# Beginning VectorE's repeated step at the gate's lower half in a software-pipelined graph network

**Trace summary.** The page is one execution under the profiler, slowest core; times in us unless marked ns, Lnnn a source line. Parts: engine busy times, 40 slices in busy tenths (PEclk is TensorE's granted clock), DMA queues, the critical chain, the costliest instruction groups (busy, mean ns, idle before and its releaser), DMA issues.

```text
span 576.9 us, 22889 instructions
## 1 busy us (share of the span) xinstructions
PE 558.2 (97%) x7972; PEld 488.5 (85%) x7972; DVE 481.3 (83%) x1790; ACT 508.1 (88%) x1450; POOL 346.5 (60%) x382
## 2 busy tenths in 40 slices
PE   7899999999999999999999999999999999999986
PEld 7777889988888988888988888988888998888775
DVE  5999989888888988888888888988888897777765
ACT  4899999999898998999899899999989999889971
POOL 1347396567755657766567766556766555753542
PEclk9999999999999999999999999999999999999999
DMA  7210111101111101111101121110111110111101
GB/s 243 63 39 11 50 57 56 51 10 58 57 55 55 54 4 52 55 55 55 55 21 34 55 55 55 55 35 19 55 55 56 56 54 8 37 57 39 39 20 37
DMA packets 28710, 28.45 MB, mean 49 GB/s; under 512 B 1776, under 2 KB 28528, under 8 KB 28656
## 3 DMA queue, kind: packets, MB, share of 16 engines
q1 hardware_dynamic: 28656, 27.73, 15.8%
HBM read 19.34 MB, written 8.39 MB: 48 GB/s over the span
## 4 chain that ended last, share of the span: by engine, by line
PE 83%; DVE 6%; ACT 5%; issue 4%; POOL 1%; DMA 0%; DVEq 0%; ACTq 0%; POOLq 0%
PE banks L1215 31%; PE banks L1208 13%; PE banks L1316 11%; PE banks L1328 9%; PE banks L1295 9%; PE banks L1230 5%; PE banks L1372 5%; ACT PT L472 2%; ACT PR L463 2%; DVE PR L743 2%; DVE bn L760 1%; DMA X<-in_x 0%; ACT GT L518 0%; DVE MN L743 0%; DVE mv L767 0%
## 5 line engine op out<-in xcount | busy, mean ns | idle before, releaser
L463 ACT ACTIVATE PR<-PR,MN 128x256 f32<-128x256 f32 x512 | 254.2, 508 | 5.4 <-DVE MN L743 5.4
L743 DVE CUSTOM_DVE_ANT_0 PR<-banks,mask 128x256 f32<-128x256 f32 x512 | 184.9, 420 | 12.8 <-PE banks L1295 12.3
L472 ACT ACTIVATE PT<-banks 128x1024 f32<-128x1024 f32 x128 | 128.3, 1025 | 2.1 <-PE banks L1316 1.9
L463 ACT ACTIVATION_READ_ACCUMULATOR PR<-PR,MN 128x1 f32 x512 | 102.2, 200 | 0.0
L336 POOL TENSOR_SCALAR ve<-mv 128x2 f32<-128x2 f32 x31 | 7.1, 228 | 149.0 <-DVE mv L767 149.0
L1316 PE MATMUL banks<-idn,PR 64*128 64x64 f32 x2048 | 82.5, 225 | 1.3 <-issue 1.3
L346 POOL TENSOR_SCALAR XN<-X,mv,rs 128x256 f32<-128x256 f32 x62 | 75.4, 1226 | 7.3 <-POOL rs L338 7.3
L1316 PEld LDWEIGHTS banks<-idn,PR 64*128 64x128 f32 x2048 | 71.9, 139 | 7.8 <-issue 2.5
L305 POOL TENSOR_SCALAR XN<-X,mv,rs 128x256 f32<-128x256 f32 x58 | 70.6, 1227 | 0.7 <-POOL rs L295 0.7
L1328 PE MATMUL banks<-PT,V 128*32 128x256 f32 x1024 | 68.5, 385 | 0.8 <-DVE MN L743 0.4
L1295 PEld LDWEIGHTS banks<-K,Q 32*128 32x128 f32 x1536 | 50.4, 184 | 20.8 <-ACT PT L472 7.8
(11 more groups left out here) (96 smaller groups left out, 1028.1 us busy)
## 6 DMA issues: line engine op xcount, KB each, us to landing
X<-in_x SPq DMA_DIRECT2D x32, 256.0 KB, 3.6
XB<-in_x SPq DMA_DIRECT2D x32, 256.0 KB, 2.9
out<-other_raw SPq DMA_DIRECT2D x31, 256.0 KB, 2.9
other_raw<-in_other_weights SPq DMA_DIRECT2D x1, 1024.0 KB, 7.4
qk_raw<-in_qk_weights SPq DMA_DIRECT2D x1, 512.0 KB, 3.9
adj_both<-in_adjacency SPq DMA_DIRECT2D x1, 512.0 KB, 4.6
rows<-in_bias_rows SPq DMA_DIRECT2D x1, 384.0 KB, 7.9
out<-other_raw SPq DMA_DIRECT2D x2, 128.0 KB, 1.9
```

Of the source, the lines that this page charges most:

```text
L463: last = act.activation(PR[p][:, h, t], PR[p][:, h, t], ACT.Exp, scale=-1.0, bias=MN[p][:, h, t:t + 1], accum_out=DEN[p][:, h, t:t + 1])
L472: act.activation(PT[p][:, u], T_ps[u].rearrange("p g h n -> p g (h n)"), ACT.Copy).then_inc(pt_ok, 1)
L743: last = dve.tensor_tensor_reduce(out=PR[p][:, h, t], in0=S_ps[h][:, t], in1=mask[:, t], scale=1.0, scalar=3e38, op0=ALU.add, op1=ALU.min, ...
```

**Timings so far.**

| | before |
|---|---|
| time, median of 3 runs | 578.91 us (578.86 to 578.94) |
| profiled execution: time, span | 578.73 us, 576.9 us |
| TensorE (PE) busy | 558.2 us, 97% |
| ScalarE (ACT) busy | 508.1 us, 88% |
| VectorE (DVE) busy | 481.3 us, 83% |
| GpSimd (POOL) busy | 346.5 us, 60% |
| share of PE in the chain that ended last | 83% |
| PE idle before score matmuls (L1295), by DVE MN | 3.3 us, 2.9 us |

**Task.**

```python
h = jnp.maximum(_layernorm(x), 0.0)
q, k, v = (split_heads(h @ W.T + b) for W, b in ((Wq, bq), (Wk, bk), (Wv, bv)))
scores = jnp.where(adj == 0, -jnp.inf, jnp.einsum('bhqd,bhkd->bhqk', q, k) * scale)
out = jnp.einsum('bhqk,bhkd->bhqd', jax.nn.softmax(scores, axis=-1), v)
x = x + out.transpose(0, 2, 1, 3).reshape(b, n, D_MODEL) @ Wo.T + bo
h = jnp.maximum(_layernorm(x), 0.0)              # the gate
mi = jnp.einsum('bkd,od->bko', h, Wi)
mj = jnp.einsum('bkd,od->bko', h, Wj)
x = x + deg[None, :, None] * (mi + b) + jnp.einsum('ij,bjo->bio', a, mj)
```

**Modification.** VectorE's step is cut at another place: it begins with `hidden_lo` and `statistics_1`, which ended the step before, with their offsets one lower so that each loop turn meets the same graphs in the same cyclic order. The opening loses one call of each and the closing gains one of each. At the end of the opening, `statistics_1(7)`, `hidden_lo(1)`, `copy_v(3)` becomes `copy_v(3)`, `hidden_lo(1)`, `statistics_1(7)`; elsewhere the order of VectorE's work is the same. No other engine's program is touched.

```diff
             def step(at):
+                run(hidden_lo, at(-6))
+                run(statistics_1, at(+0))
                 run(normalise, at(-5))
                 run(row_minima, at(-4), 4)
...
                 run(input_lo, at(-1))
                 run(copy_v, at(-3))
-                run(hidden_lo, at(-5))
-                run(statistics_1, at(+1))
 
             def opening():
...
                 run(input_lo, graph(5))
-                run(statistics_1, graph(7))
-                run(hidden_lo, graph(1))
                 run(copy_v, graph(3))
 
             def closing():
+                run(hidden_lo, graph(B - 7))
+                run(statistics_1, graph(B - 1))
                 run(normalise, graph(B - 6))
```

**After the run.** Change in run time: -0.37%.

| | before | after |
|---|---|---|
| time, median of 6 runs each | 578.89 us (578.86 to 579.57) | 576.88 us (576.58 to 577.39) |
| ratio after / before, 95% interval | | 0.9963 (0.9952 to 0.9973) |
| profiled execution: time, span | 578.73 us, 576.9 us | 576.82 us, 575.0 us |
| TensorE idle before score matmuls, by minima | 2.9 us, 9 times | 1.2 us, 2 times |

A forecast was written before the change was run, and what follows sets the result against it. The prediction took TensorE to bound the kernel in the loop; removing its 0.22 us wait in each of 9 turns saves 2.0 us, with the opening counted as nothing, giving 576.9 us, between 576.3 and 578.4 us.

The forecast's parts named there:

- The idle time is the loop boundary's: VectorE ahead of the normalisation: 0.44 us of "issue" in one step of two, waiting for no engine, read as the loop boundary.
- The gate's wait of 1.03 us covers 0.44 us, and the boundary becomes free: Ahead of the gate's lower half VectorE waits 1.03 us for ScalarE in both steps; the moved boundary's 0.44 us fits inside.
- the rest slack: Of the 0.44 us, 0.21 us reaches TensorE's score matmuls; the rest is slack, as VectorE waits 0.47 us for TensorE otherwise.
- 0.22 us in each of 9 turns, 2.0 us: TensorE's wait for row minima in the loop, 1.1 / 5 = 0.22 us a turn, should go: 2.0 us over 9 turns.
- The opening counts as nothing: End of the opening: values' copy ahead of the gate, first statistics behind it; counted as nothing, within half a microsecond either way.
- the loss of up to 2.5 us named as the strongest way to a slower kernel: Opening: graph 7's statistics behind a gate wait; 2.5 us lost against 2.0 won gives 579.4 us; slower overall had 0.06.

**Why the prediction came out, and which of its steps did not hold.**

**The cause of the gain.** VectorE's loop boundary stood directly behind the aggregates of the first statistics, two instructions of 0.25 us together that could not start before the statistics were done. Nothing long was executing to cover the loop's end and the register arithmetic behind it, and 0.44 us stuck out ahead of the normalisation once in two graphs. Four heads' row minima later that made TensorE, which is the bound, wait 0.21 to 0.31 us in eight of nine loop turns. With the boundary at its new place 0.24 of the 0.44 us are gone; so are TensorE's eight waits, and the kernel gained 2.06 us by the end of the loop. Two runs show it: with the boundary left at its new place and two memsets put ahead of the normalisation, so that the way from gate to normalisation was as long as before (2.28 us), the kernel took 578.82 us (before 578.89, after 576.88), and VectorE written out without any loop took 576.99 us.

**The idle time is the loop boundary's: held.** Without a loop it is gone, and the way from gate to normalisation is 1.73 us in both steps.

**The gate's wait of 1.03 us covers 0.44 us, and the boundary becomes free: this step failed.** 0.20 us stayed ahead of the normalisation, and what covers the rest is not the gate's wait. The profile has the control instructions of VectorE too, as DVEq. Those of L191 are the loop's: its count, its branch and the first instruction of the next turn. The first three lines are from before, at the boundary ahead of the normalisation of 275.57 us; the others are from after, at the boundary ahead of the gate of 272.53 us (ns of one, least, median and most; first and last start in us):

```profile
L191 DVEq ALU_OP  x1: 40/40/40, 274.9 to 274.9; - x1
L191 DVEq COMPARE_BRANCH  x1: 56/56/56, 275.0 to 275.0; - x1
L191 DVEq FUSED_REGOPS  x1: 63/63/63, 275.3 to 275.3; - x1
...
L191 DVEq ALU_OP  x1: 45/45/45, 270.3 to 270.3; - x1
L191 DVEq COMPARE_BRANCH  x1: 56/56/56, 270.4 to 270.4; - x1
L191 DVEq FUSED_REGOPS  x1: 63/63/63, 270.7 to 270.7; - x1
```

And VectorE's work around the second boundary, in after:

```profile
270.21 0.69 DVE L749 SCALAR_TENSOR_TENSOR HT<-banks,HT 128x512 fp32r<-128x512 f32 x1 [0.29 <-ACT HT L478]
270.82 0.68 DVE L852 TENSOR_TENSOR V<-banks,rows 128x512 f32<-128x512 f32 x1
272.53 0.76 DVE L883 SCALAR_TENSOR_TENSOR GT<-banks,GT 128x256 fp32r<-128x256 f32 x2 [1.03 <-ACT GT L518]
```

In before the loop's end ran from 274.93 to 275.34 us in the trace's finer times, and the aggregates were done at 275.13: 0.21 us stuck out. In after it ran from 270.32 to 270.73 us, under the 0.69 us of the input's lower half (HT); the values' copy (V) was queued behind. It was over before the gate's wait began at 271.50 us. It is so in all eight passages from one turn to the next.

What stayed are register instructions for the values that the normalisation waits on, three in after at the first step of a turn and none at the second. The first runs under the aggregates, the other two behind them, 0.09 us apart, and the normalisation starts 0.09 us after the last. From the end of the first to the start of the second 0.18 us pass, where 0.05 us pass between the others. By this trace's figures some 0.07 us would have stuck out without that pause (an estimate, 0.20 less 0.13 us). Its cause is open. With the boundary behind the gate it stands between the second and the third register instruction; with two memsets ahead of the gate it stands ahead of the aggregates, and then 0.07 us of idle time are left ahead of the normalisation.

That the gain was full in spite of the 0.20 us is partly luck. Only 0.21 to 0.31 of the 0.44 us had reached TensorE; the prediction called the rest slack, and what stayed happened to fit into it. Leaving out the boundary behind the other aggregates, which acts on TensorE by another path, ways from gate to normalisation of 2.01 and 1.73 us gave turns of 34.05 and 33.98 us, and ways of 2.26 to 2.29 us gave 34.26 to 34.38 us.

Program order was also too simple a picture for the cover. With the boundary one task later, behind the gate and its wait, the time was 577.21 us and no idle time showed at the boundary: the loop's end ran from 238.80 to 239.21 us, under the gate's own 0.76 us that began at 238.78, and not in the 1.02 us of waiting ahead of it. With a 0.27 us memset added directly ahead of the old boundary the way grew by only 0.03 us. VectorE's control instructions pass while work ahead of them is still executing. The Trainium skill, page "Advanced Engine Details and Errata", section "Sequencer Loop", has engine instructions pushed into a queue, and further ones read and queued while a control instruction executes; the Trainium skill's page "Perfetto Trace Analysis", section "DVE / Act Engine Instruction", has the sequencer take the next instruction as soon as the one before is in the wait queue. These two runs agree with both.

Why the cover ends at the aggregates can be read from the code: ahead of them stands a semaphore increment of its own that waits for the statistics. By "Perfetto Trace Analysis" of the Trainium skill, section "Sequencer-only Instruction", such an instruction waits in the sequencer itself, so nothing behind it can be queued meanwhile. The trace of before agrees: the statistics ended at 274.73 us, the increment executed at 274.77, the loop's count began at 274.93, and from 273.48 us to the increment there is no control instruction. No run here took the increment away.

**0.22 us in each of 9 turns, 2.0 us: right in the sum, not in its terms.** Eight turns gave 0.23 to 0.30 us each, 2.14 us together; the first gave nothing and lost 0.10 us. That the two misses nearly cancel is luck. Before the change the first turn had only 0.19 us of idle time ahead of the normalisation, as the loop's end had not been passed yet; after it has 0.43 us, as the pause between the first two register instructions is 0.41 us there and not 0.18, and TensorE waits 0.20 us.

**The opening counts as nothing: held.** In the written-out steps ahead of the loop VectorE's work on the gate starts 0.02 us earlier than before (119.05 and 119.07 us), so the loss of up to 2.5 us named as the strongest way to a slower kernel did not occur: the later statistics of graph 7 did not reach TensorE.

**What to carry to other kernels.**

A loop's boundary costs an engine what the work still executing ahead of it doesn't cover: here it cost nothing where it passed under 0.69 or 0.76 us of work, and 0.44 us or more behind two short instructions that had to wait for their own engine, with the register instructions that followed it. Look for "issue" idle time that comes once in a turn, and ask where the delay ends. The boundary moved to the wrong place cost 2.6 us here, more than the right place gained.

**What the runs showed of the hardware.**

The end of a loop turn took VectorE 0.41 us, from its count to the end of the next turn's first instruction (274.93 to 275.34 us in before). The branch itself lasts 0.056 us, and the next instruction starts 0.22 us after it. Where the loop is left, at 446.55 us, the next one starts 0.05 us after the branch. For a compare-and-branch alone the Trainium skill, "Advanced Engine Details and Errata", section "Control Flow Timing", has about 108 ns. Leaving the loop took 0.10 us by these records and agrees; going back took 0.27 us, and for a loop that goes on that measured figure counts.

Ahead of the normalisation VectorE's idle time in before is 0.19 us in the first turn, which no loop's end precedes, and 0.44 us in most of the later ones.

The same boundary left VectorE idle for 0.55 us ahead of row minima, behind aggregates of the same length. The trace shows the parts: the loop's end ran until 0.23 us after the aggregates (0.21 us ahead of the normalisation), and behind it came a register instruction and a semaphore increment of its own before the minima, together 0.32 us (0.23 us for the two register instructions ahead of the normalisation).
